# Transposing DMAs, output-weight loads and row duplication moved between the queues of a fused quantised-linear and paged-attention kernel

### What is the reference?

```python
# stage 1: a linear layer with codebook-quantised weights, on x (64, 32, 512)
delta = lora_B @ lora_A * (32 / 64)
normalized = (weight + delta) / exp(scale_log)            # 512 x 512, in groups of 128
quantized = cb[searchsorted(thresholds, normalized)]      # 64-entry codebook
w_eff = ((quantized - normalized) + normalized) * scale + delta
x = x + x @ w_eff.T
# stage 2: attention over a paged cache, 64 sequences, 32 query heads, 8 key heads of 128
q, k, v = x @ Wq.T, x @ Wk.T, x @ Wv.T                    # q and k: rmsnorm, rope
k_all = concat([k_cache[block_table], k]); v_all = concat([v_cache[block_table], v])
probs = softmax(where(valid, q @ k_all.T / sqrt(128), -1e30))
x = x + (probs @ v_all) @ Wo.T
```

### What was edited?

The diff is shown without the lists of semaphores, and with little context.

1. In the first block the doubled rows are made by copies on ScalarE and VectorE in place of four DMAs; the first six angle steps of VectorE move from ahead of the masks to between them; the third cache chunk is loaded without a wait; the closing chain of each weight bank has four fused operations of 128 columns in place of two of 512.
2. The second block ends without waiting for the stores of the new x and its transpose, whose semaphores outlive the barrier; the first readers in the third block wait for them instead. Page loads of its end start one step earlier.
3. In the third block ScalarE issues the loads of the output-weight pieces, the 40 transposing DMAs of the later pieces and the 31 transposing DMAs of the new keys, which SyncE issued before.
4. The reloading of the weight groups near tile 15 is spread over more places.

```diff
@@ -55,7 +55,7 @@
     squares={1: 0, 3: 1, 6: 3, 8: 4, 10: 5}, values=5, values_low=6, keys_low=6,
...
     rope={3: 0, 5: 1, 8: 3, 10: 4, 12: 5}, add={4: 0, 6: 1, 9: 3, 11: 4, 13: 5},
-    turn={6: 1, 10: 3, 12: 4, 14: 5}, turned={6: 0, 7: 1, 11: 3, 13: 4, 15: 5},
+    keys=12, turn={6: 1, 10: 3, 12: 4, 14: 5}, turned={6: 0, 7: 1, 11: 3, 13: 4, 15: 5},
     wo={4: (0, 1), 7: (1, 2), 8: (2, 3), 9: (3, 4), 11: (4, 7), 12: (7, 9), 13: (9, 12), 14: (12, 14), 15: (14, 16)})
...
 EPS = 1e-6
@@ -177,10 +176,14 @@
         k_loaded, v_loaded = [G.k_loaded_0, G.k_loaded_1, G.k_loaded_2], [G.v_loaded_0, G.v_loaded_1]
...
-
-        def clear():
-
-            nc.all_engine_barrier(sems_to_clear=range(nums[0], nums[-1] + 1))
+        x1_stored = [sem("x1_stored_0"), sem("x1_stored_1")]
+        xT_stored = [sem("xT_stored_0"), sem("xT_stored_1")]
+        kept = sorted(s.num if hasattr(s, "num") else int(s) for s in x1_stored + xT_stored)
+        assert kept == list(range(nums[-1] + 1, nums[-1] + 5))
+
+        def clear(stores_too=True):
+
+            nc.all_engine_barrier(sems_to_clear=range(nums[0], (kept if stores_too else nums)[-1] + 1))
@@ -301,7 +304,6 @@
                 sp.dma_start(seq_col, seqlens.rearrange("(n o) -> n o", o=1)).then_inc(G.mask_table, 16)
...
                 load(1)
-                sp.wait_ge(G.norm_done_first, 1)
                 load(2)
...
                     for f in range(HALVES):
@@ -447,11 +449,10 @@
                 values_high(0)
...
                 keys_low(0)
-                a.wait_ge(G.norm_done_first, 1)
-                for phase in range(2):
-                    rows_of = norm[64 * phase:64 * phase + 64, :]
-                    for half in range(2):
-                        a.dma_start(pair_rows[phase][64 * half:64 * half + 64, :], rows_of).then_inc(rows_paired[phase], 16)
+                for i in range(2):
+                    cols = slice(i * 2 * HID, (i + 1) * 2 * HID)
+                    a.wait_ge(G.norm_done_first, i + 1)
+                    nc.scalar.activation(pair_rows[0][0:64, cols], norm[0:64, cols], ACT.Copy).then_inc(G.rows_paired_0, 1)
                 a.wait_ge(G.steps_ready, 1)
...
                 values_low(0)
@@ -459,6 +460,10 @@
                     weights_of_pair(j)
...
                     phase, j = divmod(step, NP)
+                    if 8 <= step < 24 and step % 4 == 2:
+                        half, i = divmod((step - 8) // 4, 2)
+                        cols = slice(i * 2 * HID, (i + 1) * 2 * HID)
+                        nc.scalar.activation(pair_rows[1][64 * half:64 * half + 64, cols], norm[64:128, cols], ACT.Copy).then_inc(G.rows_paired_1, 1)
                     if phase == 0 and j + AHEAD < NP:
...
                     if phase == 1 and j == 0:
@@ -611,33 +616,36 @@
                     cols = slice(c * HID, (c + 1) * HID)
...
                     V.tensor_tensor(norm[:, cols], wgt[:, cols], delta[:, cols], ALU.add).then_inc(G.norm_sum, 1)
+                v.wait_ge(G.jump_turned, 1)
+                V.tensor_copy(jump2[0:64, :], TRp[0:64, 0:NCB:2])
+                link(V.tensor_copy(jump2[64:128, :], TRp[64:128, 1:NCB:2]))
+                link(V.tensor_copy(jump2_hi, jump2))
+                V.tensor_tensor(jump2_lo, jump2, jump2_hi, ALU.subtract).then_inc(G.steps_ready, 1)
                 for c in range(4):
...
                                         rscale_t[:, 4 * c:4 * c + 4].rearrange("p (g o) -> p g o", o=1).to_broadcast([P, 4, P]), ALU.mult)
-                m.then_inc(G.norm_done_first, 1)
-                v.wait_ge(G.jump_turned, 1)
-                V.tensor_copy(jump2[0:64, :], TRp[0:64, 0:NCB:2])
-                link(V.tensor_copy(jump2[64:128, :], TRp[64:128, 1:NCB:2]))
-                link(V.tensor_copy(jump2_hi, jump2))
-                V.tensor_tensor(jump2_lo, jump2, jump2_hi, ALU.subtract).then_inc(G.steps_ready, 1)
+                    if c % 2 == 1:
+                        m.then_inc(G.norm_done_first, 1)
+                for i in range(2):
+                    cols = slice(i * 2 * HID, (i + 1) * 2 * HID)
+                    v.wait_ge(G.norm_done_first, i + 1)
+                    V.tensor_copy(pair_rows[0][64:128, cols], norm[0:64, cols]).then_inc(G.rows_paired_0, 1)
                 def second_low(c):
...
                 second_low(0)
-                for step in range(6):
-                    angles(step)
                 for step in range(STEPS):
...
                     if j == 0:
-                        v.wait_ge(rows_paired[phase], 2 * 16)
+                        v.wait_ge(rows_paired[phase], 4)
                     V.tensor_scalar(mask16[step % RING], pair_rows[phase], thr2[:, j:j + 1], None, ALU.is_gt).then_inc(G.mask16_done, 1)
-                    if step in (1, 3):
-                        angles(6 + step // 2)
+                    if step % 2 == 0 and step < 16:
+                        angles(step // 2)
                     if step % 4 == 3 and step // 4 + 1 < NC:
...
                     if 38 <= step <= 52 and step % 2 == 0:
@@ -659,13 +667,13 @@
                     a_ = acc[:, c0:c1]
...
                     V.scalar_tensor_tensor(a_, q_bank[k], base, norm[:, c0:c1], ALU.add, ALU.subtract).then_inc(G.weff_chain, 1)
-                    v.wait_ge(G.weff_chain, 3 * k + 1)
+                    v.wait_ge(G.weff_chain, 2 * k + 1)
                     V.tensor_tensor(a_, a_, norm[:, c0:c1], ALU.add).then_inc(G.weff_chain, 1)
-                    v.wait_ge(G.weff_chain, 3 * k + 2)
-                    V.tensor_tensor(a_.rearrange("p (g i) -> p g i", i=P), a_.rearrange("p (g i) -> p g i", i=P),
-                                    scale_t[:, 4 * k:4 * k + 4].rearrange("p (g o) -> p g o", o=1).to_broadcast([P, 4, P]), ALU.mult).then_inc(G.weff_chain, 1)
-                    v.wait_ge(G.weff_chain, 3 * k + 3)
-                    V.tensor_tensor(a_, a_, delta[:, c0:c1], ALU.add).then_inc(G.weff_done, 1)
+                    v.wait_ge(G.weff_chain, 2 * k + 2)
+                    for g_ in range(4 * k, 4 * k + 4):
+                        group = slice(g_ * P, (g_ + 1) * P)
+                        m = V.scalar_tensor_tensor(acc[:, group], acc[:, group], scale_t[:, g_:g_ + 1], delta[:, group], ALU.mult, ALU.add)
+                    m.then_inc(G.weff_done, 1)
                     if k >= 1:
...
                 weff_low(3)
@@ -782,8 +790,8 @@
         def far_turned(p):
...
-        def turn_far_piece(sp, p):
-            sp.dma_start(far_turned(p).rearrange("p (c n) -> p c n", c=8), wdst[:, :, :].rearrange("p l n -> p (l n)"), transpose=True).then_inc(G.w_moved, 16)
+        def turn_far_piece(a, p):
+            a.dma_start(far_turned(p).rearrange("p (c n) -> p c n", c=8), wdst[:, :, :].rearrange("p l n -> p (l n)"), transpose=True).then_inc(G.w_moved, 16)
...
             sp.wait_ge(G.w_moved, 16 * (p - OWN + 1))
@@ -863,19 +871,17 @@
                         if t == 14:
...
                             load_new_values(sp, 0)
-                        if t == 16:
+                        if t == 15:
                             sp.wait_ge(G.pe_done, WPIECES)
...
                             load_numbers(sp, 0)
-                        if 16 <= t < 20:
-                            load_pages(sp, numbers, 1, range(4 * (t - 16), 4 * (t - 16) + 4))
+                        if 15 <= t < 19:
+                            load_pages(sp, numbers, 1, range(4 * (t - 15), 4 * (t - 15) + 4))
                         if t == 18:
...
                             load_xT(sp, 1)
-                    for done in x1_stored + xT_stored:
-                        sp.wait_ge(done, 16 * TPS // 2)
                     sp.wait_ge(G.numbers_loaded, 32)
...
                         sp.wait_ge(k_loaded[buf], 16 * NPP)
@@ -1133,7 +1139,7 @@
                     for par in range(2):
...
                         g.dma_reset(range(v_loaded[par].num, v_loaded[par].num + 1))
-            clear()
+            clear(stores_too=False)
@@ -1182,10 +1188,12 @@
                         sp.dma_start(out_d[(wo[n] - 1) % TILES], y[:, :]).then_inc(G.y_stored, 16)
...
                     load_table(sp, 1)
-                    load_y(0)
                     load_piece(sp, 0)
                     load_piece(sp, 1)
-                    pieces, stored, loaded, own = OWN, OWN, OWN, 2
+                    for done in x1_stored + xT_stored:
+                        sp.wait_ge(done, 16 * TPS // 2)
+                    load_y(0)
+                    pieces, stored, loaded = OWN, OWN, OWN
                     for batch in range(2, NB + 1):
...
                         ti, b = divmod(past, BPT)
@@ -1204,13 +1212,7 @@
                                 load_piece(sp, loaded + 2)
...
                             while pieces < OWN + PIECES and PIECE_SLOTS[pieces] + 2 <= KVH * (past + 1):
-                                sp.wait_ge(G.w_lo, pieces + 1)
-                                turn_far_piece(sp, pieces)
                                 pieces += 1
```

(34 more changed lines are left out.)

### What does the profiler show before the change?

How to read it: one execution, slowest core, us unless ns; L and a number is a source line. 1 busy time by engine, 2 the same in 40 slices (tenths; PEclk the granted TensorE clock), 3 DMA queues, 4 the chain that set the end, 5 groups by cost and what they waited for, 6 DMA issues and landing times.

```text
span 2189.4 us, 60484 instructions
## 1 busy us (share of the span) xinstructions
PE 2116.9 (97%) x17634; PEld 1374.0 (63%) x17634; DVE 1705.7 (78%) x3902; ACT 1485.1 (68%) x4966; POOL 1291.8 (59%) x2101
## 2 busy tenths in 40 slices
PE   6979899999999999999999999999999999999998
PEld 2435466666666666666666666666666666666665
DVE  8975588787778788888777777777777777777785
ACT  4834477777767677777776766766777776666664
POOL 7011156666666666666665666666666666666663
PEclk9989999999999999999999999999999999999999
DMA  7987578888888878888888686666666666666663
GB/s 232 331 273 246 173 211 209 224 221 225 225 219 222 220 224 222 227 218 225 222 245 253 180 260 187 188 188 184 181 193 179 178 193 185 180 187 184 186 180 99
DMA packets 553804, 458.70 MB, mean 210 GB/s; under 512 B 127861, under 2 KB 482500, under 8 KB 552710
## 3 DMA queue, kind: packets, MB, share of 16 engines
q1 hardware_dynamic: 508038, 314.29, 51.6%
q0 software_dynamic: 40960, 134.25, 20.3%
q10 hardware_dynamic: 4480, 6.29, 0.9%
HBM read 377.21 MB, written 56.70 MB: 198 GB/s over the span
## 4 chain that ended last, share of the span: by engine, by line
PE 74%; SPq 7%; issue 3%; POOL 2%; DMA 1%; DVE 1%; ACT 1%; another core or an unknown queue 0%; DVEq 0%; ACTq 0%; POOLq 0%
PE PR L1334 19%; PE WOp L1367 13%; PE Op L1315 13%; PE Sp L1281 13%; PE PTp L1292 10%; SPq L755 4%; PE TRp L1344 2%; PE Sp L1284 1%; PE Op L1297 1%; PE Op L1317 1%; POOL pages L736 1%; SPq L741 1%; SPq L786 1%; POOL qr L1634 1%; SPq L763 0%
## 5 line engine op out<-in xcount | busy, mean ns | idle before, releaser
L736 POOL DMA_INDIRECT pages<-values_split,rows x512 | 531.6, 1038 | 112.3 <-issue 96.3
L1334 PE MATMUL PR<-Wt,xT 128*128 128x512 f16 x2232 | 538.7, 380 | 0.0
L1418 ACT ACTIVATE pts<-PTp 128x512 f16<-128x512 f32 x512 | 306.3, 598 | 285.9 <-PE PTp L1292 219.5
L1315 PEld LDWEIGHTS Op<-pts,pages 128*128 128x128 f16 x6144 | 385.6, 98 | 130.8 <-DVE OT L1546 13.3
L1315 PE MATMUL Op<-pts,pages 128*128 128x128 f16 x6144 | 428.0, 219 | 9.6 <-DVE OT L1546 8.3
L1281 PE MATMUL Sp<-pages,qT 128*128 128x512 f16 x1536 | 416.5, 380 | 7.7 <-PEq L183 7.1
L1424 ACT ACTIVATE masked<-masked,small 128x544 f32<-128x544 f32 x512 | 380.4, 743 | 39.6 <-DVE small L1528 28.5
L1528 DVE CUSTOM_DVE_ANT_0 masked<-Sp,mask 128x544 f32<-128x544 f32 x512 | 369.8, 722 | 42.2 <-PE Sp L1284 27.3
L1533 DVE TENSOR_TENSOR pts<-PTp,pts 128x512 f16<-128x512 f32 x512 | 351.1, 686 | 57.8 <-ACT pts L1418 34.6
L1367 PE MATMUL WOp<-WoT,OT 128*128 128x512 f16 x1536 | 378.2, 379 | 0.0
L1546 DVE TENSOR_TENSOR OT<-Op,OT 128x128 f16<-128x128 f32 x512 | 148.2, 289 | 268.3 <-ACT p L1412 223.7
(11 more groups left out here) (252 smaller groups left out, 2961.4 us busy)
## 6 DMA issues: line engine op xcount, KB each, us to landing
pages<-keys_transposed SPq DMA_DIRECT2D x2048, 64.0 KB
mask<-mask_rows SPq DMA_DIRECT2D x128, 128.0 KB
v<-new_values SPq DMA_DIRECT2D x96, 128.0 KB
weights_split<-wsrc SPq DMA_DIRECT2D x40, 256.0 KB
keys_transposed<-pages SPq DMA_DIRECT2D x32, 256.0 KB, 5.6
values_split<-pages SPq DMA_DIRECT2D x16, 512.0 KB, 5.1
rope_s<-rope_table SPq DMA_DIRECT2D x32, 256.0 KB
pages<-values_split,rows POOLq DMA_INDIRECT x512
```

Of the source, the lines that this page charges most:

```text
L736: nc.gpsimd.indirect_dma_start(out=vS[:, n % 2, c, :, :].rearrange("p l n -> p (l n)"), out_offset=None, in_=v_d, in_offset=bass.IndirectO ...
L1315: nc.tensor.matmul(o, vS[:, par, c, low, h * D:(h + 1) * D], pts[:, u % 2, part, c * P:(c + 1) * P], start=(k == 0), stop=False)
L1334: m = nc.tensor.matmul(bank(k), xT[:, c, xl, :], Wp[:, c, wl, GROUP_COL[k]:GROUP_COL[k] + HID], start=(i == 0), stop=(i == NPASS - 1))
L1418: nc.scalar.activation(pts[:, u % 2, 0, :], PTp[:, :], ACT.Copy).then_inc(G.pt_hi, 1)
```

### How fast was the old version?

| | before |
|---|---|
| time, median of 3 | 2193.06 us |
| profiled execution, its own time and span | 2191.2 us, 2189.4 us |
| busy share PE, DVE, ACT, POOL | 97%, 78%, 68%, 59% |
| first mask on VectorE (L638) starts at | 31.84 us, after 1.91 us idle behind a DMA into `Wt` |
| busy PE, DVE, ACT and DMA share in 50 to 100 us | 48.30, 46.17, 42.97 of 50 us, 1.02 |
| busy PE and granted clock in 240 to 280 us | 31.98 of 40 us, 0.87 |
| busy PE and granted clock in 280 to 320 us | 36.68 of 40 us, 0.92 |
| busy PE and ACT in 320 to 400 us | 79.15 and 57.73 of 80 us |

### What did the forecast say?

TensorE, busy 97% of the span, was taken to set the pace, so only waits reaching it could be won. The sum 11 + 4 + 2 + 8 - 5 = 20 us took 2193 to 2173 us, range 2155 to 2189.

### What happened to the run time?

The kernel needs nearly the same time, 0.48% less.

The kernel after the change takes 2182.14 us (median of 6 runs, 2178.04 to 2183.01) against 2193.38 us before: the ratio is 0.9952, 95% interval 0.9939 to 0.9964, 11 us faster. One of the six executions of before, at 2339.16 us, is a slow one and not in the ratio.

The account below looks back on a forecast made before the run.

Parts of the forecast that it names:

- The first tile: Third block, first tile: ScalarE issuing each output-weight piece load behind its copy wins 11 of 13 us lost.
- The barrier and the start: Second barrier, no wait for the last store's landing: about 4 us won; start, with shorter closing chain: 2 us won.
- The rope table: Later tiles: without transposes SyncE's queue runs ahead; of VectorE's 13.4 us wait for the table, 8 us won at TensorE.
- ScalarE's time: Third block: 71 transposing issues on ScalarE, mostly absorbed, but slots with squares or scaling overrun, costing some 5 us.

### Why was the prediction half right?

The forecast was 2173 us, 20 us won, between 2155 and 2189; measured are 2182.1 us, 11 us won. The direction and the range held, the size was half, two steps missed, and one part of the change had no term in the sum. That the time came within the range owes something to luck: in the traces the first tile lost 2.9 us where 11 were to be won, and 4.2 us were won in tiles 14 and 15, where the part without a term works.

**The first tile: failed.** The prediction read 20.8 us between two piece transposes of the chain of waits as two slots, took 13 us for lost and counted 11 us back. It read the chain as if it were the engine. From 303.44 us the chain runs through SyncE's queue and the load that it issues, and TensorE's own work meanwhile is not listed. TensorE's timeline of the kernel before lists it:

```profile
302.81 0.60 PE L1352 MATMUL WOp<-ident,wsrc 128*128 128x128 f32 x4
...
306.24 0.63 PE L1352 MATMUL WOp<-ident,wsrc 128*128 128x128 f32 x4 [0.85 <-DVE WoT L1590]
...
309.19 0.63 PE L1352 MATMUL WOp<-ident,wsrc 128*128 128x128 f32 x4
...
314.44 1.12 PE L1352 MATMUL WOp<-ident,wsrc 128*128 128x128 f32 x4 [1.77 <-DMA wsrc<-in_L_cond_Wo]
...
319.99 0.91 PE L1352 MATMUL WOp<-ident,wsrc 128*128 128x128 f32 x4
...
323.73 0.63 PE L1352 MATMUL WOp<-ident,wsrc 128*128 128x128 f32 x4 [0.85 <-DVE WoT L1590]
```

Five slots lie in these 20.9 us, not two, and the wait is 1.77 us. The whole tile took 61.84 us where one without waits takes 59.52, so 2.3 us were to be had, not 11. And the tile got worse, 64.75 us, with its key transpose in ScalarE's queue: with that one transpose put back at SyncE the tile took 59.47 us and the kernel 2178.25 us (four executions, 2176.46 to 2185.15). Over the eight kernels measured, the first tile took 60.5 to 66.0 us in the four that issue this transpose from ScalarE and 59.5 to 61.8 us in the four that issue it from SyncE. Put back, it was also issued 7.5 us earlier, so whether the queue or the time brings the wait stays open.

**The barrier and the start: right.** Counted were 4 and 2 us; the barrier gave 3.4 us and the first block 1.6 us (the second block's first transpose starts at 156.44 instead of 158.04 us). The first mask came 7.5 us earlier and the 61st only 1.0 us earlier, because the angles only moved to between the masks, as was said.

**The rope table: right in its mechanism; its wins hang on more than the transposes.** Counted were 8 us. VectorE's wait for the table fell from 13.4 to 2.6 us, and with all transposes back at SyncE it was 14.1 us, so the transposes do make it late. So does the table's place in the order: issued ahead of the 16 page loads, on the kernel before, it left no wait and the kernel took 2180.53 us. Tiles 2 to 15 won 6.5 us in the profiled execution. But 4.2 us of that lie in tiles 14 and 15, where the spread of the weight groups (the 1 MB loads near tile 15) matters, for which the prediction's sum had no term: with the groups loaded two at a time again, and all else as changed, the kernel took 2188.55 us, 6.4 us more.

**ScalarE's time: the term was mis-sized, and the cost stood elsewhere.** Counted were 5 us for slots that overrun. With the transposes alone moved, tiles 2 to 13 ended 0.9 us above twelve tiles without waits; in the five kernels whose later transposes ScalarE issues it was 0.9 to 3.6 us, whatever else waits there included. The cost stood in the first tile instead, where the piece loads came late: tiles 0 and 1 took 120.4 to 127.0 us in the four kernels whose first key transpose ScalarE issues, and 119.4 to 121.8 us in the four in which SyncE does. A smaller one stood in tile 14: the values' products waited 1.0 to 4.0 us in each of the five kernels whose later transposes ScalarE issues, and in none of the other three. In all five they started 0.09 us after the last value page that GpSimd gathers had landed; what held the pages up was not tried alone.

**The main cause of the outcome.** The 11 us come from the parts of the change that do not touch the transposes: with all 71 issued by SyncE again and the rest as changed, the kernel took 2182.02 us, and with the 71 alone moved it took 2192.14 us, a ratio of 0.9998 to the kernel before. Of the parts, the first two blocks and their barrier gave 5.0 us in the trace (5.2 us between the means of the three kernels with the old blocks and the five with the new), and the spread weight groups, by their being put back, 6.4 us. The traces agree on the groups: with the transposes at SyncE in both, tiles 14 and 15 took 124.47 us with the groups in pairs and 119.06 us with them spread. The move of the piece loads was not tried alone; with the key transpose at SyncE, tiles 0 and 1 took 119.75 and 121.81 us with the loads at SyncE and 119.44 and 119.64 us with them at ScalarE. Moving the transposes wins about 5 us in tiles 2 to 13 (715.1 instead of 720.1 us with them alone moved) and loses 3.5 us in tiles 0 and 1 there, 5.1 us on top of the rest, which cancels within the spread of the runs.

The Trainium skill, page "DMA: Bandwidth & Descriptors", section "Issuing engines are not separate DMA queues", says that transfers started by different engines run on the same 16 DMA engines and interleave, and that starting them from several engines saves only the time to issue them. The traces agree: what the second queue won is SyncE's time, as VectorE's wait for the rope table fell from 13.4 to 5.6 us with the transposes alone moved. Beside this the traces show the two queues' packets slower together: while the first key transpose ran, from its first to its last packet, the DMA engines moved 125 GB/s at a share of 1.21 with it in ScalarE's queue, against 288 GB/s at 1.22 in SyncE's. Why they slow was not tried apart; that moving the key transpose brings the first tile's wait is shown, the slow packets are only seen beside it. Put back at SyncE alone, the transpose still took 4.3 us, and TensorE waited only 0.6 us for piece loads.

### What carries over to other kernels?

Before a stretch of the chain of waits is priced as lost, look at the engine's own timeline there and count its units: the chain leaves out what the engine did while another queue was followed. If a small transfer is late in a queue, try its place in the order first: issuing the rope table ahead of 16 page loads, on the unchanged kernel, gave 2180.53 us, as much as the whole change. A second issuing queue frees the first one's time but not the DMA engines, so before a transposing DMA moves there, look which transfers without slack run beside it.

### What did the runs show of the hardware that was not expected?

The first key transpose, 256 KB, took 1.4 us from first to last packet within SyncE's queue on the kernel before and 3.0 to 8.3 us in ScalarE's queue (four kernels), with the other queue's 512-byte packets at a mean of 40 to 112 ns instead of 27. With it at SyncE and the piece loads at ScalarE it took 4.3 us in one execution and 1.9 us in another, so it is not one issuing engine that is slow. Over all 71 transposes the median is 1.9 us in SyncE's queue and 2.6 to 2.9 us in ScalarE's. An issue of a transposing DMA held its engine for 1.25 to 1.28 us in the median on either queue, up to 3.38 us; a plain load of 256 KB took 0.4 us.
